# 64-wide heads of a cross-attention: from projected queries, keys and values to per-head joined weights

## The diff under test

For every head Wq Wk' and Wv Wo are formed once, ahead of the steps, by 24 transposes and 32 matmuls per stage, with 14 copies shared by ScalarE and VectorE. K and V are no longer projected: a "fold" multiplies the queries of a group by a head's 128 x 128 Wq Wk' matrix, scores are taken with the transposed context itself, and the probabilities are multiplied by the context's tokens. Each step now holds all heads of a sequence that fill the bank (4 heads in L0, 2 in L2); the number of steps stays. The exponential is one instruction for each head, with its row sum beside it; the probabilities are divided by VectorE before they are transposed. The output of a step is copied to SBUF (by ScalarE in L0, by VectorE in L2) and multiplied by each head's Wv Wo. The mask of L0 is added by VectorE instead of by a matmul. Scores run two steps ahead, the output two steps behind. In L2 the norm is applied token by token with the affine as rows.

```diff
+                def turn_weights(w, part, bank):
+                    for i in range(4):
+                        ins = nc.tensor.transpose(bank[:, i * P:(i + 1) * P], w[:, part * 4 + i, :], c.ident[:, :])
+                    ins.then_inc(prep_ready.sem, 1)
+
+                def join_weights(left, right, part, bank):
+                    half = slice(part % 2 * DH, (part % 2 + 1) * DH)
+                    for i in range(4):
+                        m = part // 2 * 4 + i
+                        ins = nc.tensor.matmul(bank[:, i * P:(i + 1) * P], left[half, m, :], right[half, m, :],
                                                start=True, stop=True)
+                    ins.then_inc(prep_ready.sem, 1)
+
...
+                def fold(u, h):
+                    nc.tensor.matmul(pj[:, :], qk[:, h, :], queries(u), start=True, stop=True)\
+                        .then_inc(fold_ready.sem, 1)
 
...
-                    if masked:
-                        nc.tensor.matmul(bank[:, :], pick[:, u, :], c.masks[:, :],
-                                         start=True, stop=False, skip_group_check=True)
+                    for i in range(HU):
+                        ins = nc.tensor.matmul(sc[q % 2][:, i * KL:(i + 1) * KL],
+                                               QA[:, hg % 2, i, b * P:(b + 1) * P], kvT[:, u, b, :, :],
+                                               start=True, stop=True)
...
+                def turn_probs(t, q, first):
+                    pe.wait_ge(weighed.sem, weighed.at(t, q + 1))
+                    if q >= 2 or not first:
+                        pe.wait_ge(turned_used.sem, turned_used.at(t, q - 1))
+                    for i in range(HU):
+                        for s in range(NS):
+                            ins = nc.tensor.transpose(pt[q % 2][:, (s * HU + i) * P:(s * HU + i + 1) * P],
+                                                      prob[:, q % 4, (i * NS + s) * P:(i * NS + s + 1) * P],
+                                                      c.ident[:, :])
...
+                def pv(t, u, q, first):
+                    b = q % GB
+                    pe.wait_ge(turned_used.sem, turned_used.at(t, q + 1))
+                    if q >= 2 or not first:
+                        pe.wait_ge(pv_used.sem, pv_used.at(t, q - 1))
+                    for s in range(NS):
+                        ins = nc.tensor.matmul(po[q % 2][:, 0:HU * P], toks[s][:, u, b, :],
+                                               probT[:, q % 2, s * HU * P:(s + 1) * HU * P],
+                                               start=s == 0, stop=s == NS - 1)
...
-                def turn_out(t, m, last=False):
...
-                    for b in range(GB):
-                        ins = nc.tensor.transpose(pt[k % 2][:, b * P:(b + 1) * P],
-                                                  on[:, m % 2, b, :], c.ident[:, :])
-                    ins.then_inc(turned.sem, 1)
...
+                def project_out(t, q, first):
+                    hg, b = q // GB, q % GB
+                    pe.wait_ge(pv_used.sem, pv_used.at(t, q + 1))
...
+                    for i in range(HU):
+                        ins = nc.tensor.matmul(acc[:, b * P:(b + 1) * P], uT[:, q % 4, i, :], vo[:, hg * HU + i, :],
+                                               start=False, stop=hg == NHG - 1 and i == HU - 1, skip_group_check=True)
+                    if q == NQ - 1:
                         ins.then_inc(out_ready.sem, 1)
...
+                wqT, wkT, wvT = wT[:, 0, :, :], wT[:, 1, :, :], wT[:, 2, :, :]
+                for w, part, bank in ((wq, 0, pt[0]), (wk, 0, pt[1]), (wq, 1, po[0]), (wk, 1, po[1]),
+                                      (wv, 0, acc), (wv, 1, sc[1])):
+                    turn_weights(w, part, bank)
+                pe.wait_ge(prep_act.sem, prep_act.at(0, 1))
+                pe.wait_ge(prep_dve.sem, prep_dve.at(0, 1))
+                join_weights(wqT, wkT, 0, sc[0])
+                join_weights(wqT, wkT, 1, pt[0])
...
+                        pe.wait_ge(proj_used.sem, proj_used.at(0, s))
+                    norm_turn(0, 0, s)
+                pe.wait_ge(prep_act.sem, prep_act.at(0, 5))
+                for k, h in enumerate(early):
+                    pe.wait_ge(proj_used.sem, proj_used.at(0, 2 + k))
+                    fold(0, h)
                 scores(0, 0, 0)
+                pe.wait_ge(prep_dve.sem, prep_dve.at(0, 3))
+                scores(0, 0, 1)
+                if NS == 1:
+                    pe.wait_ge(c.second_load.sem, c.second_loaded)
+                pe.wait_ge(prep_act.sem, prep_act.at(0, 7))
+                join_weights(wvT, wo, 0, acc)
+                join_weights(wvT, wo, 1, po[1])
+                join_weights(wvT, wo, 2, pt[0])
+                join_weights(wvT, wo, 3, pt[1])
...
-                        if q + 1 < NQ:
-                            scores(t, u, q + 1, last)
+                        t2, q2 = after(t, q + 2)
+                        if q + 2 < NQ:
+                            scores(t, u, q2, last)
                         elif not last:
-                            scores(t + 1, 1 - u, 0)
-                        m = q // QM + 1
-                        if m < M or not last:
-                            for i in EARLY.get(q % QM, ()):
-                                project(t, u, m, i, last)
-                        turn_probs(t, u, q, first)
+                            scores(t2, 1 - u, q2)
+                        for k, (step, kind, ahead, h) in enumerate(schedule):
+                            if step != q or (last and ahead):
+                                continue
+                            pe.wait_ge(proj_used.sem, proj_used.at(t, bank_use(k, last)))
+                            if kind == "norm":
+                                norm_turn(t + 1, 1 - u, h)
+                            else:
+                                fold(1 - u if ahead else u, h)
+                        if q == 0 and first:
+                            pe.wait_ge(prep_act.sem, prep_act.at(0, 9))
+                            pe.wait_ge(prep_dve.sem, prep_dve.at(0, 5))
+                        turn_probs(t, q, first)
...
+                        if q >= 4:
+                            project_out(t, q - 2, first)
...
+                def prepare(n, dst, bank, scale=1.0):
+                    act.wait_ge(prep_ready.sem, prep_ready.at(0, n))
+                    nc.scalar.activation(dst, bank[:, :].rearrange("p (m d) -> p m d", m=4), ACT.Copy, scale=scale)\
+                        .then_inc(prep_act.sem, 1)
...
+                def copy_fold(t, h):
+                    act.wait_ge(fold_ready.sem, fold_ready.at(t, h + 1))
+                    nc.scalar.copy(QA[:, h // HU % 2, h % HU, :], pj[:, :]).then_inc(proj_used.sem, 1)
+
+                def exp(t, q):
+                    act.wait_ge(min_done.sem, min_done.at(t, q + 1))
+                    for i in range(HU):
+                        cols = slice(i * KL, (i + 1) * KL)
+                        src = prob[:, q % 4, cols] if masked else sc[q % 2][:, cols]
+                        ins = nc.scalar.activation(prob[:, q % 4, cols], src, ACT.Exp, bias=mn[:, q % 2, i:i + 1],
+                                                   scale=-1.0, accum_out=total[:, q % 2, i:i + 1])
+                    ins.then_inc(exp_done.sem, 1)
+
+                def copy_probs(t, q):
+                    act.wait_ge(turned.sem, turned.at(t, q + 1))
+                    nc.scalar.copy(probT[:, q % 2, :], pt[q % 2][:, :]).then_inc(turned_used.sem, 1)
+
+                def copy_pv(t, q):
+                    act.wait_ge(pv_ready.sem, pv_ready.at(t, q + 1))
+                    nc.scalar.copy(uT[:, q % 4, :, :].rearrange("p h k -> p (h k)"), po[q % 2][:, 0:HU * P])\
+                        .then_inc(pv_used.sem, 1)
...
+                def least(t, u, q):
...
+                    view = sc[q % 2][:, :].rearrange("p (h k) -> p h k", h=HU)
+                    if masked:
...
+                        kept = prob[:, q % 4, :].rearrange("p (h k) -> p h k", h=HU)
+                        b = q % GB
+                        row = maskrow[:, u, b * P:(b + 1) * P].unsqueeze(1).to_broadcast([P, HU, P])
+                        nc.vector.tensor_tensor(kept, view, row, ALU.add).then_inc(mask_added.sem, 1)
+                        dve.wait_ge(mask_added.sem, mask_added.at(t, q + 1))
+                        view = kept
+                    nc.vector.tensor_reduce(mn[:, q % 2, :], view, AX.X, ALU.min).then_inc(min_done.sem, 1)
+
+                def weigh(t, q):
+                    dve.wait_ge(exp_done.sem, exp_done.at(t, q + 1))
+                    nc.vector.reciprocal(rs[:, q % 2, :], total[:, q % 2, :]).then_inc(recip_done.sem, 1)
+                    dve.wait_ge(recip_done.sem, recip_done.at(t, q + 1))
+                    kept = prob[:, q % 4, :].rearrange("p (h k) -> p h k", h=HU)
```

(142 more changed lines are left out.)

396 lines of the change are left out of this document (172 added, 224 removed).

## What the kernel has to compute

```python
# L0: x = layernorm(x), context as it is; 16 heads, 64 wide
q = x @ Wq.T
k, v = jnp.split(context @ Wkv.T, 2, axis=-1)            # then split in heads
sim = jnp.einsum('bhid,bhjd->bhij', q, k) * 64 ** -0.5
sim = jnp.where(mask[:, None, None, :], sim, max_neg)
out = jnp.einsum('bhij,bhjd->bhid', jax.nn.softmax(sim, axis=-1), v)
L0  = out.transpose(0, 2, 1, 3).reshape(B, Nq, 1024) @ Wout.T + b_out
# L2: xc = layer_norm(ctx), lat = layer_norm(layernorm(x)), no mask; 16 heads, 64 wide
q = lat @ Wq
k, v = jnp.split(jnp.concatenate([xc, lat], axis=1) @ Wkv, 2, axis=-1)
attn = jax.nn.softmax(jnp.einsum('bhid,bhjd->bhij', q, k) * 64 ** -0.5, axis=-1)
L2  = heads_joined(jnp.einsum('bhij,bhjd->bhid', attn, v)) @ Wout
# each: x = x + tanh(gate) * L
```

## Baseline

| | before |
|---|---|
| median of 3 runs | 3283.81 us |
| profiled execution, its time | 3282.85 us |
| its span | 3281.2 us |
| TensorE matmul busy | 2848.1 us (87%) |
| VectorE busy | 1831.0 us (56%) |
| ScalarE busy | 1620.2 us (49%) |
| L0 attention, steps run | about 28 to 620 us |
| L2 attention, steps run | about 1657 to 2623 us |
| TensorE matmul busy, 500 to 600 us (L0) | 99.90 us, granted clock 1.00 |
| TensorE matmul busy, 2000 to 2200 us (L2) | 194.64 us, granted clock 1.00 |
| VectorE busy in the same stretches | 43.91 us, 106.43 us |
| ScalarE busy in the same stretches | 58.25 us, 118.25 us |

### One profiled run, no edit

How to read it: one execution, slowest core, us unless ns; L and a number is a source line. 1 busy time by engine, 2 the same in 40 slices (tenths; PEclk the granted TensorE clock), 3 DMA queues, 4 the chain that set the end, 5 groups by cost and what they waited for, 6 DMA issues and landing times. The chain is left out here.

```text
span 3281.2 us, 57850 instructions
## 1 busy us (share of the span) xinstructions
PE 2848.1 (87%) x19974; PEld 2442.3 (74%) x19974; DVE 1831.0 (56%) x5200; ACT 1620.2 (49%) x2896; POOL 538.5 (16%) x549
## 2 busy tenths in 40 slices
PE   7999999657989993999389999999999944999967
PEld 5888888425888883999368888888888822888857
DVE  3444444696777872344245555554555587666644
ACT  4555555454444441444156565565565544555521
POOL 0000000000223323111350320320300001011115
PEclk9999999757989996999799999999999955999979
DMA  5333345000000004677440220230100000000016
GB/s 202 129 129 129 129 169 213 14 0 14 19 19 30 22 22 137 213 217 216 125 139 5 71 68 5 71 123 5 14 1 1 1 0 7 8 21 20 14 47 183
DMA packets 110647, 242.37 MB, mean 74 GB/s; under 512 B 14721, under 2 KB 53408, under 8 KB 110252
## 3 DMA queue, kind: packets, MB, share of 16 engines
q1 hardware_dynamic: 81052, 204.06, 17.6%
q0 software_dynamic: 29328, 34.77, 4.4%
HBM read 94.98 MB, written 144.70 MB: 73 GB/s over the span
## 5 line engine op out<-in xcount | busy, mean ns | idle before, releaser
L845 DVE TENSOR_REDUCE L_mx<-L_scores 128x2 f32<-128x512 f32 (+1 forms) x384 | 265.4, 691 | 465.2 <-PE L_scores L671 464.8
L671 PE MATMUL L_scores<-L_KT,L_QT 128*128 128x128 f32 (+1 forms) x2048 | 402.6, 329 | 3.6 <-issue 3.6
L696 PE MATMUL L_pv<-L_V,L_probT 128*128 128x65 f32 x3072 | 385.8, 269 | 1.1 <-DVE L_on L863 1.1
L696 PEld LDWEIGHTS L_pv<-L_V,L_probT 128*128 128x128 f32 x3072 | 373.2, 192 | 1.4 <-issue 1.4
L671 PEld LDWEIGHTS L_scores<-L_KT,L_QT 128*128 128x128 f32 x2048 | 314.7, 192 | 48.8 <-issue 30.7
L852 DVE TENSOR_TENSOR L_prob<-L_scores,L_mx 128x512 f32<-128x512 f32 x384 | 265.6, 692 | 39.9 <-DVE L_mx L845 2.3
L1471 PE MATMUL L_scores<-L_Kx,L_QT 128*128 128x128 f32 x2048 | 280.0, 281 | 4.8 <-ACT L_Kx L1597 3.0
L682 PEld LDWEIGHTS L_turned<-ident,L_prob 128*128 128x128 f32 x1536 | 181.3, 141 | 133.4 <-issue 72.8
L1471 PEld LDWEIGHTS L_scores<-L_Kx,L_QT 128*128 128x128 f32 x2048 | 268.1, 197 | 12.7 <-DVE L_prob L1694 4.1
L1604 ACT COPY L_probT<-L_turned 128x512 f32<-128x512 f32 x256 | 150.0, 586 | 255.2 <-PE L_turned L1481 254.8
L804 ACT COPY L_probT<-L_turned 128x512 f32<-128x512 f32 x384 | 225.9, 588 | 96.7 <-PE L_turned L682 93.7
(11 more groups left out here) (366 smaller groups left out, 5026.6 us busy)
## 6 DMA issues: line engine op xcount, KB each, us to landing
moe_rows_out<-zeros SPq DMA_DIRECT2D x8, 5376.0 KB, 27.7
moe_rows_in<-zeros SPq DMA_DIRECT2D x8, 4608.0 KB, 15.1
top_rows_in<-zeros SPq DMA_DIRECT2D x8, 4352.0 KB, 15.7
L1f_w_up<-in_L_w SPq DMA_DIRECT2D x79, 256.0 KB, 3.0
L1f_w_dn<-in_L_w SPq DMA_DIRECT2D x79, 256.0 KB, 3.4
L1f_xs<-moe_rows_in SPq DMA_DIRECT2D x79, 144.0 KB, 2.2
moe_rows_out<-L1f_ys POOLq DMA_DIRECT2D x79, 128.0 KB, 3.4
L3f_xs<-top_rows_in SPq DMA_DIRECT2D x23, 272.0 KB, 2.8
```

The costliest lines, as they stand in the source:

```text
L671: ins = nc.tensor.matmul(bank[:, b * KL:(b + 1) * KL], QT[:, m % 2, (b0 + b) * P:(b0 + b + 1) * P], KT[:, m % 2, h, b0 + b, :], start=not ...
L696: ins = nc.tensor.matmul(po[:, b * (DH + 1):(b + 1) * (DH + 1)], probT[:, q % 2, col:col + P], V[:, m % 2, b0 + b, s, h, :], start=s == 0, ...
L845: nc.vector.tensor_reduce(mx[:, q % 2, :], view, AX.X, ALU.max).then_inc(max_done.sem, 1)
```

## Measured

The edit saved 5.2% of the run time.

| | before | after |
|---|---|---|
| median of 4 runs | 3284.81 us (3281.42 to 3293.49) | 3115.18 us (3105.77 to 3128.73) |
| ratio to before, 95% interval | | 0.9483, 0.9440 to 0.9526 |
| profiled execution, its time | 3282.85 us | 3128.73 us |
| its span | 3281.2 us | 3127.1 us |
| TensorE matmul busy | 2848.1 us | 2693.8 us |

The kernel became 170 us faster, 5.2%. The prediction was 3055 us with 3010 to 3125: the time is inside the range, with 170 of the 229 us that its sum gave.

The account below looks back on a forecast made before the run. The prediction took TensorE to bound both stages: gains of 84 us in L0 and 207 us in L2, less about 50 us of waiting and 11 us for forming weights, net about 229 us, gave 3055 us, range 3010 to 3125.

Parts of the forecast that it names:

- the new step: L0 and L2: starts of matmuls sum to 3.94 us and 3.04 us; without stalls gains of 84 and 207 us.
- the two steps of lead: Scores run two steps ahead in both stages; some waiting was still expected, about 50 us in all.
- waiting in L0: L0: allowance of 0.1 us for stalls in each of 128 steps.
- waiting in L2: L2: allowance of 0.15 us for stalls in each of 256 steps.
- its old step: L2 before the change: 3.85 us a step, from 130 exponentials in 500 us.
- forming the weights: Ahead of the steps, mostly at L0's start: an estimated 11 us added.
- strongest way to a slower kernel: ScalarE in L0: slow summing makes a step 7.0 us, the time about 3500 us; slower by over 0.5% had chance 0.02.
- the row sums: ScalarE in L0: sums beside the exponentials come on top of 3.0 us a step, at a cost not known.
- its likely case: ScalarE in L0: at 0.2 us for each sum a step takes 3.8 us, just under TensorE.
- its slow one: ScalarE in L0: an exponential of 128 or 256 columns takes 1.3 us, about 300 us more there.

## Looking back

### Why the prediction was right, and 60 us too large

**What made it faster.** The prediction said that TensorE bounds both stages, summed the new step from the starts of matmuls in the old trace (3.94 us in L0, 3.04 in L2) and forecast a gain of the difference. That is the cause, and the runs show it. The new step of L0 was 3.94 us; a step of L2 was 3.47 us with a fold and 2.61 without, 3.04 on average. With half of the score matmuls done twice, the step of L0 went to 4.39 us and the two stages lost 51 and 101 us, 149 us in the total. With the mask put back on TensorE the step was 4.15 us, although VectorE lost 0.69 us of work. Over its stages the change gained 37 us in L0 and 151 us in L2, and with one stage changed alone the total fell by 46 and by 146 us. The largest single source is L2: no K and V projections and no transposed output, which took 0.52 us off the sum of each of 256 steps.

**Lead.** The prediction took the two steps of lead as a guard against waits and nothing more. In L0 that holds: with one step the steady step is 3.94 us still. In L2 it is a condition of the gain: with one step of lead the stage lost 116 of its 151 us, because probabilities are now divided before they are transposed and a step without a fold gives TensorE too little to do in that time. Beyond that the new order brought little of its own. Summed from start to start, the old step of L2 is 3.56 us and took 3.82, so 0.26 of it was waiting, and the new one is 3.04 and took 3.23, 0.19: some 18 of the 151 us.

**Where 60 us went.** The sum gave 229 us, the runs 170. The account below is a sum of stages of one execution of each kernel, and its last term is what is left over. Four terms were mis-sized. First, waiting in L0, taken as 0.1 us a step, was 0.23 (17 us over 128 steps): in each group fold, mask row and norm share one PSUM bank and wait for ScalarE's copies, 0.75 and 0.69 us, and the step with the norm takes 6.42 us. Second, waiting in L2, taken as 0.15, was 0.19 (9 us), and its old step was 3.82 us and not 3.85, which came from counting 130 instructions in a window that held 131 steps (8 us). For both allowances the prediction gave no source, and the old trace had one: its steps, summed in the same way, are 4.36 us in L0 and 3.56 in L2, so 0.24 and 0.26 of 4.60 and 3.82 were waiting already. With these in place of 0.1 and 0.15 its own sum would have given some 183 us; the two stages gained 188. Third, forming the weights and the longer filling and draining cost about 18 us in L0, where the sum had 11 for both stages: the first scores start at 40.6 in place of 28.7 us, as the first six folds go one by one through the single bank; some 4.5 us of it is the clock, granted at 0.50 while they ran and at 1.00 in four other variants of the changed kernel, whose scores began at 35.7 to 36.3 us. Fourth, the remaining 18 or so are put down to half clock in the last layer's attention, in code that is unchanged; nothing in the prediction speaks of it. The profiled execution, 14 us slower than the median, lost 33 us there.

**What makes TensorE pause before the half clock is not shown.** In the trace of the changed kernel, in the last layer's attention, TensorE pauses for 2.56 and 1.84 us without a wait that the profile names and then runs at a granted clock of 0.50 for some 24 us; later it pauses for 2.54 us and runs at 0.50 for some 30. The page "TensorE: Matmul & The Clock Gate" of the Trainium skill, section "What's actually happening", knows two levels of this clock, 1.2 and 2.4 GHz, and ties the lower one to an array that was idle; the windows at 0.50 and 1.00, and the pause before the fall, agree with it. All that follows L2 lasted 672 us in the changed kernel, 662 to 678 in three others with both stages changed, and 639 to 641 with the mask put back on TensorE and with either stage changed alone. So in these traces neither stage brings it by itself. The nearest suspect is the loading of instructions: in the four traces with the long part, the profile's "instruction" DMA queue moved 13 or 14 packets within 140 us of the last layer's attention, and in the four with the short part, the kernel before among them, none. That TensorE waits for these packets was not tried, and why some variants load there and others don't is open.

**ScalarE and the strongest way to a slower kernel.** The prediction feared the row sums and priced an exponential with its sum at 0.5 us at worst in its likely case, 1.3 in its slow one; it took 0.39 to 0.40. ScalarE alone never bound. What the prediction missed is a ring of two engines in L0: VectorE divides one step, then masks and reduces the next, for which the next exponentials wait, and the next division waits for those. With the row minimum taken a second time, 0.60 us more on VectorE, the ring was 4.54 us, so it is 3.94 without: level with TensorE's sum to 0.01 us. Busy shares hide it, 57% on VectorE and 76% on ScalarE. The page "Perfetto Trace Analysis" of the Trainium skill, section "Identifying the Most-Contended Engine", calls occupancy a fair measure of how close these two engines are to their roofline; here it shows room that the ring doesn't have. By this reading a further cut of TensorE's work alone would have gained nothing in the steady step of L0; that was not tried.

### What to carry to other kernels

Sum a TensorE-bound step from start to start of its matmuls, not from their listed durations; that sum was exact to 0.01 us here, and all the error lay outside the steady steps, in group edges, filling and draining, and a lower clock. Take the allowance for waiting from the old kernel, as what its measured step has over its own sum: here 0.24 and 0.26 us before, 0.23 and 0.19 after. When work leaves the bounding engine, add up each ring through the other engines as well (what an instruction waits for, and what waits for it, until it comes round), since a ring can bind while its engines look half idle. And judge a small change by the trace of its stage: here a 33 us swing in untouched code hid an 18 us loss completely.

### What was not expected of the hardware

The sum beside an exponential is an instruction of its own in the trace (0.19 us listed), but it overlaps the next exponential: 128 columns with their sum cost 0.39 us from start to start, 256 columns 0.46. Two pauses of TensorE, 2.56 and 1.84 us, were followed by some 24 us at a granted clock of 0.50; if that halves the work done in them, pauses of 4.4 us in all cost about 16 us (an estimate).
